# Two direct adapter products instead of three, with wd loaded ahead of the third adapter

**Trace summary.** One profiled execution on the slowest core, in us unless ns is written; L12 is line 12 of the kernel. 1 busy time (PEld: TensorE's weight loads), 2 busy tenths in 40 slices (PEclk: granted clock), 3 DMA queues, 4 the chain that ended last, 5 costly groups with the idle time before them and its releaser, 6 DMA issues.

```text
span 157.0 us, 2183 instructions
## 1 busy us (share of the span) xinstructions
PE 151.4 (96%) x824; PEld 128.3 (82%) x824; DVE 77.4 (49%) x137; ACT 57.0 (36%) x108; POOL 8.5 (5%) x24
## 2 busy tenths in 40 slices
PE   5899999999999999999999999999999999999992
PEld 2289899799898889998889788778888888889892
DVE  1001899689997966756840354428343423000321
ACT  3001488596879435332901513035444100000000
POOL 2000011161240000000000000000000000000000
PEclk9999999999999999999999999999999999999999
DMA  2899999999958000000000000000000042200224
GB/s 70 266 330 419 408 408 398 397 398 347 383 174 296 1 4 0 0 0 0 4 0 0 0 0 0 0 4 0 0 0 0 0 132 73 67 0 0 67 67 134
DMA packets 10074, 19.03 MB, mean 121 GB/s; under 512 B 1360, under 2 KB 5456, under 8 KB 10064
## 3 DMA queue, kind: packets, MB, share of 16 engines
q1 hardware_dynamic: 8992, 17.57, 31.2%
q0 software_dynamic: 496, 1.05, 2.2%
q10 hardware_dynamic: 576, 0.27, 0.7%
HBM read 16.79 MB, written 2.10 MB: 120 GB/s over the span
## 4 chain that ended last, share of the span: by engine, by line
PE 87%; DMA 6%; SPq 4%; issue 1%; DVE 0%
PE bank L694 27%; PE bank L695 26%; PE bank L696 26%; DMA staged<-w 6%; PE bank L810 2%; SPq L252 2%; PE bank L742 1%; PE bank L726 1%; PE bank L826 1%; SPq L257 1%; PE bank L865 1%; SPq L247 0%; SPq L265 0%; PE bank L878 0%; DVE x L614 0%
## 5 line engine op out<-in xcount | busy, mean ns | idle before, releaser
L614 DVE TENSOR_TENSOR x<-bank,x 128x512 f32<-128x512 f32 (+1 forms) x9 | 5.7, 632 | 25.4 <-PE bank L696 25.4
L694 PE MATMUL bank<-y_hi,wd_hi 128*128 128x256 f32 (+1 forms) x60 | 17.7, 296 | 0.1
L695 PE MATMUL bank<-y_lo,wd_hi 128*128 128x256 f32 (+1 forms) x60 | 17.4, 290 | 0.0
L696 PE MATMUL bank<-y_hi,wd_lo 128*128 128x256 f32 (+1 forms) x60 | 17.4, 290 | 0.0
L726 PEld LDWEIGHTS bank<-x,staged 128*128 128x128 f32 x96 | 10.9, 192 | 3.0 <-issue 3.0
L485 DVE TENSOR_TENSOR y_lo<-bank,y_hi 128x512 fp32r<-128x512 f32 x8 | 5.5, 686 | 14.6 <-ACT y_hi L355 14.6
L726 PE MATMUL bank<-x,staged 128*128 128x128 f32 x96 | 11.4, 277 | 1.1 <-DMA staged<-w 1.1
L695 PE MATMUL bank<-x1s_lo,w_hi 128*128 128x512 f32 x32 | 12.5, 390 | 0.0
L694 PE MATMUL bank<-x1s_hi,w_hi 128*128 128x512 f32 x32 | 12.5, 390 | 0.0
L696 PE MATMUL bank<-x1s_hi,w_lo 128*128 128x512 f32 x32 | 12.5, 390 | 0.0
L694 PEld LDWEIGHTS bank<-y_hi,wd_hi 128*128 128x128 f32 x60 | 11.4, 191 | 0.9 <-DVE y_lo L485 0.5
(11 more groups left out here) (116 smaller groups left out, 345.5 us busy)
## 6 DMA issues: line engine op xcount, KB each, us to landing
staged<-w SPq DMA_DIRECT2D x18, 512.0 KB, 9.8
x<-xT SPq DMA_DIRECT2D x7, 256.0 KB, 8.1
out<-x SPq DMA_DIRECT2D x7, 256.0 KB, 2.6
staged<-wd SPq DMA_DIRECT2D x2, 512.0 KB, 9.8
staged<-worg SPq DMA_DIRECT2D x2, 512.0 KB, 9.0
staged<-down SPq DMA_DIRECT2D x2, 512.0 KB, 8.6
staged<-up SPq DMA_DIRECT2D x2, 512.0 KB, 5.1
lora_a_sb<-lora_a POOLq DMA_DIRECT2D x8, 64.0 KB, 5.1
```

The lines of the kernel that those rows point to most:

```text
L614: nc.vector.tensor_tensor(x1_tile, by_batch(bank[at][:, :])[:, b0:b1, :], x1_tile, ALU.add)\
L694: nc.tensor.matmul(acc, s_hi, m_hi, start=first, stop=False)
L695: nc.tensor.matmul(acc, s_hi, m_lo, start=False, stop=False)
L696: return nc.tensor.matmul(acc, s_lo, m_hi, start=False, stop=last)
```

**Timings so far.**

- time, median of 3 runs: 158.36 us (158.18 to 158.41)
- the profiled execution: time, span: 158.69 us, 157.0 us
- PE busy: 151.4 us, 96%
- PEld busy: 128.3 us, 82%
- DVE busy: 77.4 us, 49%
- ACT busy: 57.0 us, 36%
- PE's waits in the first 65 us: 1.6 us on the zeros, 1.1 us on staged weights (3 times)
- granted TensorE clock: 1.00 throughout
- four transposes of one adapter's product (L742): 0.44 us
- ACT's copy of one product (L345): 0.60 us
- ACT's rounding of one weight chunk (L326): 1.0 us

**Reference program.**

```python
y = einsum('bsi,boi->bso', x, L0_cond_weight[itok_B_0_15])        # the adapter, "A"
w_deq = blockwise(L0_ffn_weight, scale_inv)                       # 128x128 blocks, "wd"
x = x + einsum('bsi,oi->bso', y, w_deq) + L0_ffn_bias             # "F"
c = einsum('bsi,oi->bso', x, L1_cond_weight) + bias + lora(x)     # "C"
x = x + einsum('bsi,oi->bso', c, W_org) + mixture_of_loras(c)     # "D", "G", "U"
```

**Patch.** Two adapters are direct instead of three. Both wd chunks now stand ahead of the third adapter's in the stream. The third adapter is split and multiplied in three passes, behind the first part of F, and its product is copied and turned. The first part of F waits for wd tile by tile instead of two tiles at a time. One matmul of zeros goes to another bank, so that three are still made at the start.

```diff
-    DIRECT = 3
+    DIRECT = 2
...
-    stream = chunks_of(*(("w0", b) for b in range(DIRECT - 1)))
-    for c in range(CHUNKS):
-        stream += [("w0", DIRECT - 1, c), ("wd", 0, c)]
+    stream = chunks_of(*(("w0", b) for b in range(DIRECT)), ("wd", 0))
...
@@ ScalarE
             split_wd(3)
+            split_x(2)
+            split_weight("w0", 2, 0)
+            split_weight("w0", 2, 1)
             split_x(3)
             split_weight("w0", 3, 0)
+            copy_y(2)
             split_weight("w0", 3, 1)
+            split_x(4)
             split_y(2)
-            split_x(4)
             split_weight("w0", 4, 0)
...
@@ TensorE
             def stage_f0_first():
                 pe.wait_ge(y_lo, HB // 2)
-                for c in range(CHUNKS):
-                    pe.wait_ge(wd_lo, CK * (c + 1))
+                for k in range(KT):
+                    pe.wait_ge(wd_lo, k + 1)
                     for m in range(KT):
-                        f_tile(0, 0, m, range(c * CK, (c + 1) * CK))
+                        f_tile(0, 0, m, [k])
...
             pe.wait_ge(zeros_ready, 1)
+            nc.tensor.matmul(bank[7][:, :], zeros[:, 0:P], zeros[:, :], start=True, stop=True)
             for b in range(DIRECT):
                 nc.tensor.matmul(bank[b][:, :], zeros[:, 0:P], zeros[:, :], start=True, stop=False)
...
             stage_f0_first()
             stage_a(DIRECT, 0)
             stage_a(DIRECT, 1)
+            stage_a_and_turn(DIRECT + 1)
             stage_a_and_turn(HB)
             stage_f0_second(lambda: turn_y(HB))
```

More of the change, by code:

```diff
@@ L79, in adaln_ffn_program @@
     chunk_no = {key: n for n, key in enumerate(stream)}
-    assert DIRECT * CHUNKS + CHUNKS == STAGES
     def is_direct(key):
```

**Outcome.** Slower: a run takes 3.9% more time than it did.

The changed kernel takes 165.04 us (median; 163.29 to 165.92), against 158.51 us for the kernel before, measured beside it. The ratio is 1.0388 (95% interval 1.0353 to 1.0424): slower, and above the predicted range. Ratios are of fast executions alone, so they are not exactly the quotients of the medians.

A forecast was written before the change was run, and what follows sets the result against it. The prediction took TensorE to bound this stretch. It put delays of about 2.4, 1 and 1.2 us at some 4.3 us in all, part perhaps hidden, and forecast 162.4 us, range 160.4 to 164.6, slower 0.93.

The forecast's parts named there:

- what the direct product had covered: TensorE between second adapter and F: idle some 3.3 us, from 15.6 to 18.9, until VectorE has prepared wd.
- the length of the first part of F: First part of F on TensorE: takes 5.8 us, as before the change, so it would end near 24.7.
- the waits at the fourth and fifth adapters: TensorE waits 1 us for the fourth adapter's second chunk and 1.2 us more for the fifth's first, behind ScalarE's copy.
- 2.4, 1.0 and 1.2 us: Delays on TensorE: about 2.4 us through F and the third adapter, 1 us at the fourth, 1.2 us at the fifth.
- a part may be hidden: Whole kernel: a part of the some 4.3 us of delay may not show in the time; no size given.
- The other side: Whole kernel: wd ready when the second adapter ends, splits keep ahead, only saved TensorE work left, 157.3 us; faster 0.05.
- the saving: Third adapter on TensorE: 3.2 us as three passes against about 4.0 direct; with its last-chunk wait, about 1 us removed.

**Why the prediction was wrong: right causes, and a clock that was left out.**

**Main cause.** The change put the first part of F, the product with the scaled weights wd, straight behind the second adapter. VectorE has to prepare wd, and it was not told to do so any earlier. The change also put the rounding of the fourth adapter's second chunk, and with it the fifth adapter's first, behind a copy on ScalarE that waits for TensorE. TensorE lost time in both places: 3.45 us of idle time ahead of F, a clock at half speed in F after it (1.48 us), and 2.37 us of waits in the fourth adapter and ahead of the fifth. Together that is 7.3 us. Against it stand 0.95 us, as the direct third product had taken 4.06 us and its three passes and transposes take 3.11, and 0.3 us of small differences; 6.07 us are left at the second part of F. The test: with only the lists of ScalarE and VectorE reordered in these two places, and everything else of the change kept, the kernel took 158.64 us instead of 165.04, and 158.35 is the time before.

**Right: what the direct product had covered.** The prediction said that F would wait for wd because VectorE takes it up only after the second product's split, that TensorE would be idle for some 3.3 us, and that an earlier landing would not help. The trace has 3.49 us of waiting for the first low part of wd. With wd taken up ahead of that split and the rest of the change kept, scaling began at 13.63 us instead of 16.49, released by wd's own landing, F began at 16.37 instead of 18.71, and the kernel took 160.96 us. With only the order changed and the third adapter left direct, the kernel took 163.04 us, and 161.00 in an execution with a full clock: the order costs time by itself, whatever the form of the product. The Trainium skill, page "PSUM — Partial Sum Buffer", section "Engine vs sequencer instructions", says that the queues of ScalarE and VectorE are strictly first in, first out. The traces agree: with wd first in VectorE's list its scaling began at 13.63 us, and behind the split, with the same load issued at the same 5.81 us, at 16.49, although VectorE stood idle for 2.93 us ahead of that split.

**Wrong: the length of the first part of F.** The prediction carried its 5.8 us over from before and put nothing down for a fall of the clock. That is the step that failed. In the profiled execution it took 7.30 us. For 1.1 us after its start the matmuls still came about 0.12 us apart; then the granted clock was 0.50, the lower of the two levels (1.2 GHz), from about 19.9 to 23.3 us, and they came 0.21 us apart. Ahead of F the engine had stood idle for 3.45 us. With products of zeros in that stretch and F starting as late as before, the clock stayed at 1.00 and F took 5.83 us. That kernel took 163.68 us instead of 165.04, but its executions differ by 1.5 us at a full clock, so the 1.48 us of the traces are the better measure. The Trainium skill, page "TensorE: Matmul & The Clock Gate", section "Part 1: The HAM clock gate", says that "the default state is throttled, and activity releases the throttle", and that the moment of the change varies from run to run. This trace agrees on the release: the clock was back at 1.00 from about 23.3 us, while TensorE worked without a gap. A throttled start is not seen here, as the traces begin at 1.00, and no run here shows the moment of the change in a second execution of the same kernel. The mean clock does vary: of the changed kernel's six executions one, of 163.29 us, had a mean clock of 1.000; 164.54, 164.70 and 165.39 us had 0.988 to 0.990, and 165.70 and 165.92 us 0.979. The 165.39 us are more than that clock explains, and why is open.

**Right in place and in total: the waits at the fourth and fifth adapters.** The prediction had 1.0 and 1.2 us of waits there, because ScalarE rounds the fourth adapter's second chunk only after it has copied the third product. The trace has 5.48 us from the start of the fourth adapter to that of the fifth, where 2.75 us of products and 0.36 us of transposes would do: 2.37 us. It names VectorE's low part for the first wait (1.19 us) and ScalarE's copy for the second (0.71 us). The second is better read as the fifth adapter's first low part, which is done near 34.1 when TensorE goes on at 34.24: the copy that the fifth adapter waits for, of the third product, had been made by 29.56. With both chunks rounded and split ahead of the copy, in a kernel with products of zeros in the idle stretch, the time went from 163.68 to 161.41 us.

**The sum.** The prediction's own terms, 2.4, 1.0 and 1.2 us, add up to 4.6 us of delay, and not to the 4.3 that it wrote. It then put the likeliest time at 162.4, another 0.3 us less, for "a part may be hidden"; nothing was hidden. Measured in the profiled execution: 6.07 us at the start of the second part of F, 1.48 of it the slow F. Without that, 4.6 us are left, as the terms had it; that they agree so closely is in part luck, as F began 0.2 us earlier than predicted and the waits were 0.2 us longer. Two of the six executions, of 163.29 and 164.54 us, lie inside the range of 160.4 to 164.6. The median lies above it, and without the 1.48 us it would not. The range had room for small errors of the terms, and none for a stretch in which every matmul takes nearly twice as long.

**The other side.** The prediction's best case, 157.3 us, had wd ready when the second adapter ends, and about 1 us of TensorE's work saved. An early wd is not enough: even with both orders put right F waits 1.46 us, for the split of the second product, which starts only when that product is done. And the saving was priced too high: the direct product's 4.0 us were two busy times, each with a tail that the next matmul overlaps. Left direct behind F, the third adapter took 3.48 us, against 3.11 us for three passes and transposes, so about 0.4 us is saved; the 4.06 us that its stage took before include waits, one of 0.21 us on its last chunk. Hence 158.64 us and no gain.

**What to carry to other kernels.**

Before two stages of the bottleneck engine are swapped, ask which preparation of another engine the first of them had been hiding, and whether that preparation now stands early enough in that engine's own list; an input that lands earlier helps nobody while it stands behind other work in an in-order queue. Price an idle stretch of TensorE twice: by its own length, and by what the matmuls behind it may cost at half clock (here 1.5 us more behind 3.45 us of idle time in the traced execution, and nothing in others). And look in each list for an instruction that waits for the bottleneck engine and has work behind it that the same engine needs soon.

**What the hardware showed that was not expected.**

- In the changed kernel the clock fell late. F began at full pace at 18.71 us, behind the idle stretch, and the granted clock was 0.50 only from about 19.9 us on, while PE was busy without a gap, until about 23.3 us. It is not always so: in a kernel that kept the third adapter direct behind F, and whose GpSimd loads came late for that reason, TensorE waited 4.63 us up to 49.12 us, and the clock was at 0.50 from about 47.5 us, still inside the wait, until about 54.3 us.
- The same idle stretch of 3.49 us did not always cost the clock. With the third adapter left direct behind F, one execution kept a clock of 1.000 (161.00 us), and others had means of 0.987 and 0.979 (162.62 to 163.69 us).
- An idle stretch of 1.42 us ahead of F, with wd prepared earlier, left the clock at 0.997 or more in all four executions.
